# Routing weights through DRAM instead of matmuls, a bf16 gather, a combination by slot groups and a new order in a two-layer attention and mixture-of-experts kernel

**Profile.** One profiled execution on the slowest core, in us unless ns is written; L12 is line 12 of the kernel. 1 busy time (PEld: TensorE's weight loads), 2 busy tenths in 40 slices (PEclk: granted clock), 3 DMA queues, 4 the chain that ended last, 5 costly groups with the idle time before them and its releaser, 6 DMA issues.

```text
span 195.9 us, 4384 instructions
## 1 busy us (share of the span) xinstructions
PE 184.0 (94%) x1570; PEld 147.0 (75%) x1570; DVE 119.3 (61%) x369; ACT 109.0 (56%) x286; POOL 67.8 (35%) x134
## 2 busy tenths in 40 slices
PE   8999899899999989999999997799999999999995
PEld 2566667587888967577776974577999878899874
DVE  4388355889975691629689998950525998111231
ACT  4397473667536628754875134456799540576620
POOL 6379201527406961105575652081230001700000
PEclk9999999999999999999999999999999999999999
DMA  5999200000000000000000000000000000100001
GB/s 166 326 434 432 124 3 0 3 3 2 0 3 0 0 3 0 2 3 2 0 3 0 0 0 3 2 3 0 0 2 3 0 3 13 40 3 0 0 3 54
DMA packets 3478, 8.04 MB, mean 41 GB/s; under 512 B 513, under 2 KB 2689, under 8 KB 3202
## 3 DMA queue, kind: packets, MB, share of 16 engines
q1 hardware_dynamic: 3024, 7.37, 10.2%
q10 hardware_dynamic: 434, 0.39, 0.6%
HBM read 7.24 MB, written 0.52 MB: 40 GB/s over the span
## 4 chain that ended last, share of the span: by engine, by line
PE 75%; DVE 13%; ACT 5%; issue 4%; POOL 1%; ACTq 0%; DVEq 0%; POOLq 0%
PE ps L1072 10%; PE ps L1094 8%; PE ps L1166 6%; PE ps L1155 6%; PE ps L1186 5%; PE ps L895 4%; PE ps L1007 4%; PE ps L1131 4%; PE ps L983 4%; PE ps L994 3%; ACT probs L476 3%; PE ps L959 3%; DVE hid L750 2%; PE ps L918 2%; DVE nm L681 2%
## 5 line engine op out<-in xcount | busy, mean ns | idle before, releaser
L387 POOL TENSOR_TENSOR hid<-hid,wb_sb 128x256 f32<-128x256 f32 x32 | 22.5, 728 | 26.1 <-ACT wb_sb L520 25.8
L681 DVE TENSOR_REDUCE nm<-ps 128x16 f32<-128x1024 f32 x16 | 18.8, 1218 | 9.3 <-PE ps L962 8.5
L476 ACT ACTIVATE probs<-ps 128x512 f32<-128x512 f32 x32 | 17.1, 601 | 10.4 <-PE ps L994 10.4
L1072 PE MATMUL ps<-xnT,wg_sb 128*128 128x256 f32 x72 | 21.8, 393 | 0.3 <-ACT probs L476 0.2
L549 ACT ACTIVATE wg_sb<-ps,cols_sb 128x130 f32<-128x130 f32 x64 | 18.1, 376 | 5.9 <-PE ps L1166 3.8
L377 POOL TENSOR_TENSOR hid<-hid,score 128x1040 f32<-128x1040 f32 x4 | 9.5, 2391 | 31.1 <-DVE hid L817 31.1
L444 ACT ACTIVATE xn<-xs,shift,rstd 128x128 f32<-128x128 f32 x32 | 13.9, 488 | 11.0 <-POOL shift L357 11.0
L513 ACT ACTIVATE sg<-ps 128x256 f32<-128x256 f32 (+1 forms) x36 | 13.4, 381 | 11.4 <-PE ps L1072 10.5
L1072 PE MATMUL ps<-xnT,wu_sb 128*128 128x256 f32 x64 | 19.0, 379 | 0.0
L1094 PE MATMUL ps<-wd_sb,hid 128*128 128x128 f32 x144 | 18.5, 278 | 0.0
L1094 PEld LDWEIGHTS ps<-wd_sb,hid 128*128 128x128 f32 x144 | 17.5, 191 | 0.7 <-POOL hid L387 0.2
(11 more groups left out here) (141 smaller groups left out, 354.7 us busy)
## 6 DMA issues: line engine op xcount, KB each, us to landing
w_sb<-in_w SPq DMA_DIRECT2D x2, 2048.0 KB, 12.7
wg_sb<-in_wg SPq DMA_DIRECT2D x1, 576.0 KB, 6.0
xs<-in_x SPq DMA_DIRECT2D x4, 128.0 KB, 4.3
wu_sb<-in_wu SPq DMA_DIRECT2D x1, 512.0 KB, 6.8
wd_sb<-in_wd SPq DMA_DIRECT2D x1, 512.0 KB, 7.1
out_x<-xb SPq DMA_DIRECT2D x8, 64.0 KB, 1.6
wT_sb<-in_wT ACTq DMA_DIRECT2D x2, 128.0 KB, 3.7
wT_sb<-in_wT SPq DMA_DIRECT2D x1, 256.0 KB, 5.1
```

What stands on the lines that cost most here:

```text
L387: pool.tensor_tensor(h, h, wb_sb[:, m % NG0, :], ALU.mult).then_inc(hid0_ready, 1)
L476: act.activation(probs[n % 2][:, 2 * r:2 * r + 2, :], ps[:, bank, :].rearrange("p (j s) -> p j s", j=2), ACT.Exp, scale=ISQ).then_inc(prob ...
L681: dve.tensor_reduce(nm[n % 2][:, qt, :, 0:HG], src, AX.X, ALU.max, negate=True).then_inc(max_ready, 1)
L1072: ins = pe.matmul(ps[:, bank, k * S:(k + 1) * S], w[:, e, :].rearrange("d e i -> d (e i)"), xnT[b][:], start=True, stop=True)
```

**Starting point.**

- median of 3 runs: 197.86 us (197.14 to 198.13)
- profiled execution: 197.79 us, span in the profile 195.9 us
- granted TensorE clock: 1.00 of full speed
- TensorE matmul busy: 184.0 us, 94%
- VectorE busy: 119.3 us, 61%
- ScalarE busy: 109.0 us, 56%
- GpSimd busy: 67.8 us, 35%
- DMA: 8.04 MB, nearly all within the first fifth of the span

**Computes.**

```python
# x (4, 256, 128), ctx (4, 64, 128), all float32
x = x + cross_attention_0(layernorm(x), ctx, tau, delta)      # 16 heads of 8
x = x + ffn_0(layernorm(x))
x = x + cross_attention_1(layernorm(x), ctx, tau, delta)
x = x + ffn_1(layernorm(x))

def ffn_0(x):                                                 # 16 experts of 64, top 2, and a shared one
    logits = sigmoid(x @ gate_w + gate_b)
    values, indices = top_k(logits, 2)
    values = values / sum(values)
    hg, hu = einsum('bsd,edi->bsei', x, wg), einsum('bsd,edi->bsei', x, wu)
    all_outputs = einsum('bsei,eid->bsed', silu(hg) * hu, wd)
    return x + shared_mlp(x) + weighted(all_outputs, values, indices)

def ffn_1(x):                                                 # 8 experts of 512; each picks 65 tokens of a batch
    scores = softmax(x @ router_w.T)
    gate_vals, sel_idx = top_k(scores.T, 65)
    tokens = x[b_idx, sel_idx]
    h = gelu(einsum('becd,edh->bech', tokens, w1) + b1)
    y = einsum('bech,ehd->becd', h, w2) + b2
    return zeros.at[b_idx, sel_idx].add(y * gate_vals)
```

**Patch.** The routing weights stay float32: one transpose turns a batch's weights, a DMA stores them to a DRAM buffer, and two DMAs read them back, each row repeated over 64 partitions, into a buffer for a whole batch; the spreading matmuls, their copies and the split into bf16 parts go. The gather multiplies three bf16 parts of the normalised tokens, made by ScalarE and GpSimd, with a bf16 one-hot matrix. The combination goes by groups of slots: each of the five groups of y is turned, copied and multiplied into the sums of all four token tiles, so that the banks of a half fill together; the fifth copy moves to ScalarE. The result is stored by one DMA for each batch. The choice of tokens reads its scores from PSUM in its first round, and the step lists of all engines are reordered; that of TensorE is shown.

```diff
+    out_batch = out.rearrange("b (p q) d -> b p (q d)", q=QT)
+    wgt_rows = nc.dram_tensor("wgt_rows", [B, QT * E0, P], F32, kind="Internal").ap()
...
+        y_wide = sb("y_wide", [P, NM * BH * D])
+        ctx_sb = y_wide[:, 0:B * 2 * S2].rearrange("p (b e k) -> p b e k", b=B, e=2)
+        row1 = y_wide[0:1, B * 2 * S2:B * 2 * S2 + R_N + B * S2]
...
+        wgt = sb("wgt", [P, E0, QT])
+        wgtT = [sb(f"wgtT{b}", [QT * E0, P]) for b in range(B)]
         sg = [sb(f"sg{i}", [P, S]) for i in range(NG0)]
-        wb_sb = sb("wb_sb", [P, NG0, S])
+        gated_wide = sb("gated_wide", [P, NM, TH, P])
+        wb = [sb("wb", [P, NC0, S])[:],
+              gated_wide[:].rearrange("p m t s -> p (m t s)")[:, 0:NC0 * S].rearrange("p (c s) -> p c s", c=NC0)]
...
+        onehot = [free0[h][:, W1H:W1H + W1H // 2].bitcast(BF16).rearrange("p (q b e c) -> p q b e c", q=QT, b=BH, e=E1)
+                  for h in range(NH)]
+        XP0 = W1H + W1H // 2
+        xp, xp_rest = [], []
+        for b in range(B):
+            at = XP0 + (b % BH) * 5 * QT * D // 2
+            flat = free0[b // BH][:, at:at + 3 * QT * D // 2].bitcast(BF16)
+            xp.append(flat.rearrange("p (i q d) -> p i q d", i=3, q=QT))
+            flat = free0[b // BH][:, at + 3 * QT * D // 2:at + 5 * QT * D // 2]
+            xp_rest.append(flat.rearrange("p (q d) -> p q d", q=QT))
...
-            for n in range(NH * TH):
-                sp.wait_ge(out_ready, n + 1)
-                b, q = divmod(n, QT)
-                sp.dma_start(out_batch[b, :, q, :], xb[b][:, q, :]).then_inc(stored, 16)
-            sp.wait_ge(stored, 16 * NH * TH)
+            for b in range(B):
+                sp.wait_ge(wgtT_ready, b + 1)
+                sp.dma_start(wgt_rows[b], wgtT[b][:]).then_inc(wgt_stored, 16)
+                sp.wait_ge(wgt_stored, 16 * (b + 1))
+                if b >= 2:
+                    sp.wait_ge(hid0_ready, NC0 * (b - 1))
+                rows_c = wgt_rows[b].rearrange("(c e q) p -> e c (q p)", e=2, q=QT)
+                for e in range(2):
+                    sp.dma_start(wb[b % 2][I0 * e:I0 * (e + 1)],
+                                 rows_c[e][None].broadcast_to([I0, NC0, S])).then_inc(wb_ready, 16)
+            for b in range(B):
+                sp.wait_ge(out_ready, b + 1)
+                sp.dma_start(out_batch[b], xb[b][:].rearrange("p q d -> p (q d)")).then_inc(stored, 16)
+            sp.wait_ge(stored, 16 * B)
...
+            def part_less(b, i):
+                pool.wait_ge(xp_cast[b], i + 1)
+                pool.tensor_tensor(xp[b][:, 2] if i else xp_rest[b], xp_rest[b] if i else xn[b][:], xp[b][:, i],
+                                   ALU.subtract).then_inc(xp_less[b], 1)
             def weigh0(b, c):
-                m = NC0 * b + c
                 h = hid0[b // BH][:, c, b % BH]
-                pool.wait_ge(wb_ready, m + 1)
+                if c == 0:
+                    pool.wait_ge(wb_ready, 32 * (b + 1))
                 pool.wait_ge(gu_ready, (NC0 + 1) * b + c + 2)
-                pool.tensor_tensor(h, h, wb_sb[:, m % NG0, :], ALU.mult).then_inc(hid0_ready, 1)
+                pool.tensor_tensor(h, h, wb[b % 2][:, c, :], ALU.mult).then_inc(hid0_ready, 1)
...
-            def spread_copy(b, c, bank):
-                m = NC0 * b + c
-                act.wait_ge(wb_done, m + 1)
-                if m >= NG0:
-                    act.wait_ge(hid0_ready, m - NG0 + 1)
-                act.activation(wb_sb[:, m % NG0, :], ps[:, bank, 0:S], ACT.Copy).then_inc(wb_ready, 1)
...
+            def part_cast(b, i):
+                if i:
+                    act.wait_ge(xp_less[b], 1)
+                else:
+                    act.wait_ge(xn_ready[b], QT * 4)
+                    act.wait_ge(down0_done, BH * (b // BH + 1))
+                act.activation(xp[b][:, i], xp_rest[b] if i else xn[b][:], ACT.Copy).then_inc(xp_cast[b], 1)
+            def xsel_copy(f, k, bl, bank):
                 if f:
-                    act.wait_ge(up1_done, E1 * f)
-                for k in range(2):
-                    act.wait_ge(gather_done, 2 * (BH * f + bl) + k + 1)
-                    src = ps[:, banks[k], 0:4 * CAP].rearrange("p (e c) -> p e c", e=4)
-                    ins = act.activation(xsel[:, 4 * k:4 * k + 4, bl, :], src, ACT.Copy)
-                ins.then_inc(xsel_ready, 1)
-            def gatedT_copy(f, n, bank):
-                act.wait_ge(gatedT_done, 5 * f + n + 1)
-                act.activation(gatedT[:, 4 * n:4 * n + 4, :], ps[0:MS, bank, :].rearrange("m (i s) -> m i s", i=4),
+                    act.wait_ge(up1_done, E1 * f - E1 // 2 * (1 - k))
+                act.wait_ge(gather_done, 2 * BH * f + BH * k + bl + 1)
+                src = ps[:, bank, 0:4 * CAP].rearrange("p (e c) -> p e c", e=4)
+                act.activation(xsel[:, 4 * k:4 * k + 4, bl, :], src, ACT.Copy).then_inc(xsel_ready, 1)
+            def gatedT_copy(f, m, bank):
+                act.wait_ge(gatedT_done, NM * f + m + 1)
+                if f:
+                    act.wait_ge(*scattered(f - 1, m))
+                elif m == 0:
+                    act.wait_ge(hid0_ready, NC0 * B)
+                act.activation(gatedT[:, m], ps[0:MS, bank, :].rearrange("k (t s) -> k t s", t=TH),
                                ACT.Copy).then_inc(gatedT_ready, 1)
+            def y_copy_last(f, bank):
+                act.wait_ge(yTT_done, NM * (f + 1))
+                if f:
+                    act.wait_ge(*scattered(f - 1, NM - 1))
+                act.activation(y[:, NM - 1], ps[0:MS, bank, 0:BH * D].rearrange("k (b d) -> k b d", b=BH),
+                               ACT.Copy).then_inc(y_last, 1)
...
-                mark(dve.scalar_tensor_tensor(wgt, th, 1.0, pick[:], ALU.add, ALU.mult))
-                link(dve.scalar_tensor_tensor(wgt_parts[:, :, 0, :], th, 1.0, pick[:], ALU.add, ALU.mult))
-                mark(dve.tensor_tensor(wgt_rest, wgt, wgt_parts[:, :, 0, :], ALU.subtract))
-                link(dve.tensor_tensor(wgt_parts[:, :, 1, :], wgt, wgt_parts[:, :, 0, :], ALU.subtract))
-                dve.tensor_tensor(wgt_parts[:, :, 2, :], wgt_rest, wgt_parts[:, :, 1, :],
-                                  ALU.subtract).then_inc(wgt_ready, 1)
+                dve.scalar_tensor_tensor(wgt[:].rearrange("p e q -> p q e"), th, 1.0, pick[:], ALU.add,
+                                         ALU.mult).then_inc(wgt_ready, 1)
...
-            def choose_start(f, bank):
+            def choose_first(f, bank):
                 dve.wait_ge(scoreT_done, f + 1)
-                if f:
-                    dve.wait_ge(slotT_done, f)
-                dve.tensor_copy(sT.rearrange("r (p q) -> r q p", q=QT),
-                                ps[0:BH * E1, bank, 0:S].rearrange("r (q p) -> r q p", q=QT)).then_inc(sT_ready, 1)
+                sT = ps[0:BH * E1, bank, 0:S].rearrange("r (q p) -> r p q", q=QT)
+                link(dve.max(m8[:], sT))
+                dve.match_replace(work.rearrange("r (p q) -> r p q", q=QT), m8[:], sT, -1.0).then_inc(sT_ready, 1)
...
-            def y_copy(f, u, bank):
-                n = (8, 2)[u]
-                dve.wait_ge(yTT_done, 2 * f + u + 1)
-                if f and u == 0:
-                    dve.wait_ge(scatter_done, TH * f)
-                src = ps[0:MS, bank:bank + 2 - u, :].rearrange("m n (i d) -> m (n i) d", d=D)[:, 0:n, :]
-                dve.tensor_copy(y[:, 8 * u:8 * u + n, :], src).then_inc(y_ready, 1)
-            def finish(f, t, bank):
-                b, q = BH * f + t // QT, t % QT
-                dve.wait_ge(scatter_done, TH * f + t + 1)
-                dve.tensor_tensor(xb[b][:, q, :], ps[:, bank, 0:D], xs[b][:, q, :], ALU.add).then_inc(out_ready, 1)
+            def y_copy(f, m, bank):
+                dve.wait_ge(yTT_done, NM * f + m + 1)
+                if f:
+                    dve.wait_ge(*scattered(f - 1, m))
+                dve.tensor_copy(y[:, m], ps[0:MS, bank, 0:BH * D].rearrange("k (b d) -> k b d", b=BH)).then_inc(y_ready, 1)
+            def finish(f, bl, bank):
+                b = BH * f + bl
+                dve.wait_ge(batch_done, b + 1)
+                dve.tensor_tensor(xb[b][:], ps[:, bank, 0:S].rearrange("p (q d) -> p q d", q=QT), xs[b][:],
+                                  ALU.add).then_inc(out_ready, 1)
...
-                pe.wait_ge(bf16_ready, 2)
-                dst = ps[:, bank, :].bitcast(BF16)
-                for q in range(QT):
-                    ins = pe.transpose(dst[0:NROWS, q * P:(q + 1) * P],
-                                       wgt_parts[:, q].rearrange("p c e -> p (c e)"), ident_b[:])
+                ins = pe.transpose(ps[0:QT * E0, bank, 0:P], wgt[:].rearrange("p e q -> p (e q)"), ident)
...
-            def spread_weights(b, c, bank):
-                claim([bank], wb_ready, NC0 * b + c + 1)
-                if c == 0:
-                    pe.wait_ge(wgtT_ready, b + 1)
```

(139 more changed lines are left out.)

305 lines of the change are left out of this document (114 added, 191 removed).

**Estimate beforehand.** The prediction took TensorE to bound the kernel and summed 197.9 - 3.5 - 1.7 - 2.2 - 5 + 3 + 0.4 = 188.9 us; it predicted 188.5 us, range 181 to 196.

**After the run.** The kernel now needs 3.3% less time.

The changed kernel took 193.46 us (median of four runs, 190.01 to 194.89), the kernel before 197.53 us. The ratio is 0.967, with an interval from 0.957 to 0.978, so 4.4 to 8.6 us less. Timed again beside the experiments it took 191.55 us (six runs, 189.72 to 191.79) against 197.71 us, ratio 0.966 (0.963 to 0.970). The profiled execution took 190.01 us, with a span of 188.1 us where it was 195.9 us.

The account below looks back on a forecast made before the run.

Parts of the forecast that it names:

- TensorE as the bound: Whole kernel: three quarters of the chain that ended last is matmul time, so a cut on TensorE counts almost in full.
- The spreading matmuls, 3.5 us: Routing weights, TensorE: 32 spreading matmuls removed, at 0.44 us for four, 3.5 us less.
- The copy of y, 2.2 us: Last scatter's 1.56 us wait: copy cut into five pieces, four passing before the last expert's output; 1.1 us per half.
- The gather in bf16, 1.7 us: Gather on TensorE: 16 records in 3.51 us, twice, become 48 bf16 matmuls; 7.0 falls to 5.3 us.
- Five us given back by ScalarE's and VectorE's relief and by the new order: Up-projection's feeders lose spreading copies and routing work; with the new order, 5 of the 48 us of waits come back.
- The trip, 10 us long and 3 us exposed: Per batch, store, wait and 1 MB broadcast: 10 us from weights to first weighing; 3 us new waiting in all.
- The stores at the end, 0.4 us: End of the kernel: two whole-batch stores replace four small ones, 0.4 us more.
- The other side, 202 us if the trip lay open: Broadcast as long as the 2 MB load, exposed 4 us for three batches, order giving nothing: about 202 us; slower 0.11.

**Why the prediction was right in its direction and too high in its gain.**

The forecast was 188.5 us, 9 us less than before (its terms add up to 188.9; the 188.5 leaves out the 0.4 us of the stores at the end). The kernel was measured at 193.46 us and, timed again, at 191.55 us; by the ratios to the kernel before, it gained 6.5 and 6.6 us. The main cause of the gain is work and waits taken from TensorE, which bounds the kernel: the spreading matmuls in the first expert layer, the copy of y ahead of each scatter in the last, and a part of the gather. Of what is gained there, 1 to 2 us are given back where the weights' trip through DRAM isn't covered. Below, the old order means the step lists of before up to the end of the first expert layer, with the new lists behind it; without the trip, the weighings read constants in place of the routing weights.

- **TensorE as the bound: right.** Without the trip and in the old order, the kernel took 189.99 us against 197.71 us of before, nearly 8 us less. What went is mostly work and waits of TensorE; ScalarE's spreading copies and VectorE's splitting of the weights went with it, so the run doesn't show TensorE's work alone.
- **The spreading matmuls, 3.5 us: right.** In that run the first expert layer ended 3.1 us earlier than before in the same order (the last residual at 112.80 against 115.92).
- **The copy of y, 2.2 us: right, if anything low.** With y turned and copied only when all experts were there, the kernel took 193.66 us, 2.1 us more by the medians and 3.4 us by the ratios to before, and in the profiles 3.8 us more behind the first expert layer; TensorE waited 0.83 and 0.84 us for the copies again, and 0.97 and 0.54 us for the last experts.
- **The gather in bf16, 1.7 us: about right on TensorE, not fully seen in the time.** In the second half it fell from 3.75 to 2.85 us, 0.9 us; if the first half's 3.51 us fell to the same, which is an estimate, 1.6 us in both. With a float32 gather and no bf16 parts the whole kernel lost only 0.6 us by the medians and 1.2 us by the ratios, with intervals that touch.
- **Five us given back by ScalarE's and VectorE's relief and by the new order: wrong. This is the step that made the forecast of the gain too high.** Without the trip the old order took 189.99 us and the new one 189.72 us, so the order up to the end of the first expert layer wins nothing by itself that the times show; in the profiled executions it is 2.3 us ahead, less than half of the 5. The relief shows nothing either beyond the spreading's own 3.5 us: in the old order, with it, the first expert layer ended 3.1 us earlier. The estimate took a share of the 48 us that the chain doesn't spend on matmuls, without asking which wait ends earlier. Such shares don't tell: without the trip, matmuls held 84% of the chain in the old order and 69% in the new one, VectorE 5% and 14%, at the same time. What the order does is hide the trip: with the trip and the old order the kernel took 211.74 us, and 207.05 us when the bf16 parts of the gather were also moved out of the way.
- **The trip, 10 us long and 3 us exposed: right in its length for two batches, too short for one, and a little too dear in its exposure.** From the turned weights to the first weighing it took 9.4 us for batch 1 (copy at 57.49, weighing at 66.89), of which the store is 1.38 and the broadcast of 1 MB 7.03 us, and 12.3 us for batch 2 (62.47 to 74.79), whose store took 4.3 us. Without the trip, the kernel took 189.72 instead of 191.55 us, so 1.8 us were exposed by the medians, about 1 us by the ratios, and in the profiles 2.0 us. The Trainium skill's page "DMA: Bandwidth & Descriptors", section "Measured (HBM→SBUF, 128 partitions, SWDGE, issued from GpSimd)", states 6.15 us of DMA time for 1 MB. The 7.03 us here run from the issue of the second of two DMAs by SyncE to its landing, so the two aren't like for like, and the measured one decides.
- **The stores at the end, 0.4 us: right in size, by luck in part.** From the second half's first scatter to the end took 6.99 us before and 7.54 us after, 0.55 us more. Only about 0.25 us of it stand behind the last sum, where the stores are left; ahead of them, the chain ends with two sums of 0.42 us where it ended with one of 0.29 us.
- **The other side, 202 us if the trip lay open: the right danger, priced too low.** In the old order TensorE waited for a trip in two batches, not three, but it cost 14 to 22 us (the most with the gather's parts placed behind the late weighings), of which 8.4 us are one wait of TensorE for the first late weighing; its granted clock falls to 0.50 meanwhile, as told below.

The sum with the measured terms: 3.1 for the spreading, about 1 for the gather, 2.1 to 3.4 for the copy of y, none for the order, less 1 to 2 for the trip and 0.55 at the end, is 3.7 to 6.0 us, where 6.5 and 6.6 us were measured by the ratios. In the profiled executions, where 7.8 us were gained, the terms come closer: up to the end of the first expert layer 3.35 us, which is 3.1 for the spreading and 2.3 for the order less 2.05 for the trip, and behind it 4.45 us, near 1.6 for the gather and twice the 1.56 us of the copy of y, less 0.55. Whether those 2.3 us are the order's stays open, since two runs of the changed kernel differ by as much, 190.01 and 192.14 us. What makes its runs differ wasn't found, and it isn't the trip alone, since they differed without it too.

**What to carry to other kernels.**

A trip through DRAM in place of matmuls is worth what it takes from the bounding engine only if the order puts work of its whole length, here 9.4 to 12.3 us, between the values and their first use on every in-order queue: the same change with the old order lost 3 to 7% where the new order won 3.4%. Credit a new order with the waits that a run shows it to end, not with a share of all waits in the chain; here it was worth everything as a cover and, by the times, nothing by itself. A copy that an engine waits for at the end of a stage is best cut into pieces that follow the stage's own pieces.

**What the runs showed of the hardware.**

With the trip and the old order of steps, TensorE stood for 8.4 us and its granted clock was 0.50, the 1.2 GHz level, from 49.0 to 52.8 us; the matmuls behind it began at that level (four records of the down-projection took 1.22 us, where four that began 4 us later took 0.61 us), and it was 1.00 again in the stretch from 57 to 60 us. Behind a second wait, of 11.0 us, it was 0.50 from 123.5 to 128 us. The Trainium skill's page "TensorE: Matmul & The Clock Gate", section "What's actually happening", names the same two levels, 1.2 and 2.4 GHz, and the trace agrees, with 0.50 and 1.00 of the full clock. A stall of TensorE thus cost more than its own length, as the first matmuls behind it took twice their time.

A late weighing also delayed work that needed no weights: in the changed kernel GpSimd stood until 74.79 us for a broadcast, and the square roots of another batch, behind it in the queue, reached TensorE 1.40 us late.

A small store can take several times as long from one batch to the next: in the changed kernel the 16 KB of weights took 1.4 us to land for the first two batches and more than 4 us for the other two. Batch 2's was issued while batch 1's broadcast still ran, but in the old order batch 3's took 3.5 us with no broadcast under way, so the cause stays open.
